# Roots of the keys and of head pair 0 taken together on ScalarE, and head pair 1 moved behind pair 0's first masks

## The edit

In layers 1 and 2 the sums of squares of K and of pair 0 are put side by side in one tile, `lead`. ScalarE takes the logarithm and then the exponential of all of them (`lead_roots`), and VectorE refines the result with one Newton step (`refine_roots`). GpSimd takes roots only for the null key, for the layer norms and for pairs from 1 on. K and V are projected ahead of the first query rows. ScalarE makes both copies of K's high half. The query rows of pair 0 are turned into two banks, one a head; ScalarE copies the first out and VectorE the second. What pair 1 needs on VectorE, TensorE and ScalarE is written at later places of pair 0's turn, and so are the two halves of V. One activation table that holds both functions is loaded by hand, with one for the experts' bias network in between.

```diff
+            def lead_sums(it):
+                n = T + 2 * TILES[it.layer]
+                link(vec.tensor_reduce(lead[:, 0, T:n]..., qsq[:, 0:TILES[it.layer]], AX_X, ALU.add))
+                vec.tensor_scalar(lead[:, 3, T:n], lead[:, 0, T:n], ..., ALU.mult, ALU.max).then_inc(q_summed, 1)
+
+            def refine_roots(it):
+                dve.wait_ge(q_rsqrt, it.count(2, 2, 1))
+                link(vec.tensor_tensor(square, root, root, ALU.mult))
+                link(vec.scalar_tensor_tensor(square, square, -0.5 / LIFT ** 2, bounded, ALU.mult, ALU.mult))
+                link(vec.scalar_tensor_tensor(refined, square, 1.5, root, ALU.add, ALU.mult))
...
+                def lead_roots(it):                     # ScalarE
+                    act.wait_ge(k_bounded, layer)
+                    act.wait_ge(q_summed, it.count(1, 1, 1))
+                    nc.scalar.activation(lead[:, 1, 0:n], lead[:, 3, 0:n], ACT.Ln).then_inc(q_rsqrt, 1)
+                    act.wait_ge(q_rsqrt, it.count(2, 1, 1))
+                    nc.scalar.activation(lead[:, 2, 0:n], lead[:, 1, 0:n], ACT.Exp, bias=lift_bias[:],
+                                         scale=-0.5).then_inc(q_rsqrt, 1)
+                def high_keys():
+                    act.wait_ge(kn2_ready, layer)
+                    nc.scalar.copy(ks[:], kn2[:].unsqueeze(2).to_broadcast([P, T, 2, DH])).then_inc(ks_high, 1)
...
+                keys_norm(layer)                        # VectorE, the lead-in
+                lead_sums(Item(layer, 0))
+                step(vec.tensor_tensor(kn[:], kv_rows(0), kscale..., ALU.mult))
+                mask_column(layer)
+                refine_roots(Item(layer, 0))
+                vec.tensor_tensor(kn2[:], kn[:], lead[:, 5, 0:T]..., ALU.mult).then_inc(kn2_ready, 1)
+                first_scaled(Item(layer, 0))
+                low_keys(layer)
+                first_high(Item(layer, 0))
+                if layer == 2:
                     pair_sum(Item(layer, 1))
-                first_queries(Item(layer, 0))
+                first_low(Item(layer, 0))
...
                 def null_sum(it):
                     if it.n == 0:
+                        dve.wait_ge(qT_done, it.count(1, 1))
+                        vec.tensor_copy(qT[0][:, 1, ...], turned(layer, second_head_turned[...])).then_inc(qT_second, 1)
                         dve.wait_ge(qT_copied, it.count(1, 1))
-                        vec.tensor_copy(qB[0][0:DH, :, ...], qT[0][0:DH, :, ...]).then_inc(qB_first, 1)
+                        vec.tensor_copy(qB[0][0:DH, 0, ...], qT[0][0:DH, 0, ...]).then_inc(qB_first, 1)
...
                 def body(before2, before, it, after, after2):      # VectorE, layer 1
-                    q_high_half(after)
+                    if not second_pair(after):
+                        q_high_half(after)
                     null_part(before)
                     mask_tile(it, 0, 0)
+                    if second_pair(after):
+                        pair_sum(after)
                     mask_tile(it, 0, 1)
                     mask_tile(it, 0, 2)
+                    first_values(it)
                     low_half(before, 1, 0)
                     mask_tile(it, 0, 3)
                     low_half(before, 1, 1)
                     mask_tile(it, 1, 0)
+                    if second_pair(after):
+                        q_high_half(after)
                     q_sum(after2)
                     mask_tile(it, 1, 1)
...
                 def short_body(before2, before, it, after, after2):  # VectorE, layer 2
                     mask_tile(before, 0, 0)
+                    if second_pair(it):
+                        q_high_half(it)
                     q_sum(after)
...
                 def body(before2, before, it, after, after2):      # TensorE, layer 1
                     score(it, 1, 0)
-                    q_turn(after)
+                    if not second_pair(after):
+                        q_turn(after)
...
                     score(it, 1, 3)
+                    if second_pair(after):
+                        q_turn(after)
...
                 def body(before2, before, it, after, after2):      # ScalarE, layer 1
                     q_copy(after2)
...
-                    qT_copy(after)
+                    if not second_pair(after):
+                        qT_copy(after)
...
                     exp(it, 1, 1)
+                    if second_pair(after):
+                        qT_copy(after)
```

More of the change, by code:

```diff
@@ L8 @@
+import math
 from contextlib import ExitStack
@@ L52 @@
 NORM_SCALE = 32.0
+LIFT = 2.0 ** 15
 N_BIAS = 4
@@ L112, in build @@
         minus_half = sb("minus_half", [P, 1])
+        lift_bias = sb("lift_bias", [P, 1])
         table_probe = sb("table_probe", [P, 1])
@@ L148, in build @@
         nkn = sb("nkn", [P, DH])
-        kss = sb("kss", [P, 3, T])
+        lead = sb("lead", [P, 6, 3 * T])
         nss = sb("nss", [P, 4])
@@ L228, in build @@
         psX16 = psX[:].bitcast(F16)
+        second_head_turned = psT[0][:].bitcast(F16)
         x_loaded = sem("x_loaded")
@@ L261, in build @@
         ks_ready = sem("ks_ready")
+        ks_high = sem("ks_high")
+        kn2_ready = sem("kn2_ready")
+        k_bounded = sem("k_bounded")
         kT_done = sem("kT_done")
@@ L294, in build @@
         qT_copied = sem("qT_copied")
+        qT_second = sem("qT_second")
         qB_first = sem("qB_first")
@@ L612, in q_squares @@
                         nc.gpsimd.tensor_tensor(qsq[:, 0:tiles], qraw[:, 0:tiles], qraw[:, 0:tiles], ALU.mult).then_inc(q_squared, 1)
-                    elif it.n == 0:
-                        rsqrt(rsq("k", layer), kss[:, 0], kss[:, 1], kss[:, 2], 1.0, 1e-24)
                 def q_rsqrt_norm(it):
-                    if not it or not norm:
+                    if not it or not norm or it.n == 0:
                         return
@@ L927, in pair_turn @@
                         for t in range(tiles):
-                            ins = pe.transpose(psX16[:, (tiles * h + t) * P:(tiles * h + t + 1) * P],
-                                               qs[:, t, h, :, :].rearrange("p c d -> p (c d)"), ident16[:])
+                            o = second_head_turned[:, t * P:(t + 1) * P] if it.n == 0 and h else \
+                                psX16[:, (tiles * h + t) * P:(tiles * h + t + 1) * P]
+                            ins = pe.transpose(o, qs[:, t, h, :, :].rearrange("p c d -> p (c d)"), ident16[:])
                     ins.then_inc(qT_done, 1)
@@ L936, in null_scores @@
                     if it.n == 0:
+                        pe.wait_ge(qT_second, layer + 1)
                         pe.wait_ge(kT_by_act, layer + 1)
@@ L955, in score @@
                         if it.n == 0:
-                            pe.wait_ge(qB_first, layer + 1)
+                            pe.wait_ge(qB_first, 2 * layer + 1)
                         else:
@@ L960, in score @@
                             pe.wait_ge(qB_copied[it.n % 2], 16 * seen)
+                    if h == 1 and t == 0 and it.n == 0:
+                        pe.wait_ge(qB_first, 2 * layer + 2)
                     await_(pe, masked, number - 2)
@@ L1027, in last_sums, with second_pair @@
                         project(layer, t, PAIRS)
+                def second_pair(it):
+                    return it is not None and it.n == 1
                 def raw_body(before2, before, it, after, after2):
@@ L1129, in _ @@
         def _(act):
+            nc.scalar.preload_act_table_set("natural_log_exp_and_others")
             act.wait_ge(pool_step, 2)
@@ L1192, in _ @@
                     if e - 1 in MLP_TURN[stage]:
+                        if e - 1 == MLP_TURN[0][0]:
+                            nc.scalar.preload_act_table_set("silu_and_others")
                         network_silu(MLP_TURN[stage].index(e - 1), stage, free_banks(e - 1))
+                if e - 1 == MLP_TURN[1][1]:
+                    nc.scalar.preload_act_table_set("natural_log_exp_and_others")
                 if e - 1 in MLP_HEADS:
@@ L1252, in lead_in @@
                     if norm:
+                        lead_roots(Item(layer, 0))
+                        high_keys()
                         pair_squares(Item(layer, 1))
@@ L1263, in qT_copy @@
                     act.wait_ge(qT_done, it.count(1, 1))
+                    if it.n == 0:
+                        nc.scalar.copy(qT[0][:, 0, 0:tiles * P].rearrange("p (t n) -> p t n", n=P),
+                                       turned(layer, psX16[:, 0:tiles * P])).then_inc(qT_copied, 1)
+                        return
                     nc.scalar.copy(qT[it.n % 2][:, :, 0:tiles * P].rearrange("p h (t n) -> p h t n", n=P),
@@ L1583, in keys_norm @@
                 dve.wait_ge(kv_squared, layer)
-                vec.tensor_reduce(kss[:, 0], ksq[:], AX_X, ALU.add).then_inc(rsq_in, 1)
-                step(vec.tensor_tensor(kn[:], kv_rows(0), kscale[:, layer, :].unsqueeze(1).to_broadcast([P, T, DH]), ALU.mult))
```

(85 more changed lines are left out.)

23 lines of the change are left out of this document (9 added, 14 removed).

## The computation

```python
x = x + _L0_cond_ref(x, cond_64, ...)      # experts
x = x + _L1_cond_ref(...)                  # layer 0: q, k as they are
x = x + _L2_cond_ref(...)                  # layer 1: normed q, k
x = x + _L3_cond_ref(...)                  # layer 2: the same

def _L2_cond_ref(x, mask, g_norm, Wq, Wkv, q_scale, k_scale, null_kv, null_attn_bias, ...):
    xn = ln(x, g_norm)                     # x: 512 x 256, 16 heads of 64
    q = (xn @ Wq).reshape(b, n, 16, 64).transpose(0, 2, 1, 3)
    k, v = split(xn @ Wkv)                 # one K and one V for all heads
    k, v = with_null_row(k, v)
    q = q / max(norm(q), 1e-12) * q_scale
    k = k / max(norm(k), 1e-12) * k_scale
    sim = einsum('bhid,bjd->bhij', q, k) * 8.0 + attn_bias
    attn = softmax(where(causal, neg, sim))
    return ln(einsum('bhij,bjd->bhid', attn, v) @ Wout, g_out)
```

## The kernel as it stood

| what | value |
|---|---|
| time, median of 3 runs | 374.76 us (371.92 to 379.08) |
| the profiled execution | 374.36 us, span 372.6 us |
| PE, PEld | 317.4 us (85%), 255.6 us (69%) |
| DVE | 300.5 us (81%) |
| ACT | 242.1 us (65%) |
| POOL | 146.9 us (39%) |
| chain of waits by engine | PE 31%, DVE 28%, ACT 16%, issue 10%, POOL 6%, DMA 6% |

### Its profile

How to read it: one execution, slowest core, us unless ns; L and a number is a source line. 1 busy time by engine, 2 the same in 40 slices (tenths; PEclk the granted TensorE clock), 3 DMA queues, 4 the chain that set the end, 5 groups by cost and what they waited for, 6 DMA issues and landing times.

```text
span 372.6 us, 9306 instructions; the slowest of 8 cores (362.1 to 372.6 us)
## 1 busy us (share of the span) xinstructions
PE 317.4 (85%) x3310; PEld 255.6 (69%) x3310; DVE 300.5 (81%) x933; ACT 242.1 (65%) x636; POOL 146.9 (39%) x208
## 2 busy tenths in 40 slices
PE   2479979697879999978978799999888977999893
PEld 1156646343858999968867489999767864888682
DVE  0286999978689999997385889999984677999964
ACT  3246554334379999997214699999985034799950
POOL 3182449146653222100165645555200347465201
PEclk9857999899999999999999699999999987899999
DMA  4749991000704544473000032532621000000000
GB/s 127 220 109 299 329 328 58 0 5 3 258 14 157 172 162 157 127 234 106 4 0 0 6 81 75 168 105 73 182 76 58 0 2 1 17 16 7 19 2 28
DMA packets 18846, 35.24 MB, mean 95 GB/s; under 512 B 3920, under 2 KB 10576, under 8 KB 17776
## 3 DMA queue, kind: packets, MB, share of 16 engines
q1 hardware_dynamic: 18224, 29.39, 26.6%
q10 hardware_dynamic: 576, 5.24, 3.9%
HBM read 31.99 MB, written 0.34 MB: 87 GB/s over the span
## 4 chain that ended last, share of the span: by engine, by line
PE 31%; DVE 28%; ACT 16%; issue 10%; POOL 6%; DMA 6%; SPq 1%; DVEq 0%; POOLq 0%; ACTq 0%
ACT over L1273 7%; PE bank L812 6%; PE bank L978 5%; ACT over L1283 4%; DVE over L1766 4%; DMA over<-in_experts_dram 3%; DVE over L1776 3%; PE bank L966 3%; PE bank L967 3%; DMA qB<-qT 3%; PE bank L839 2%; PE bank L733 2%; DVE x L1511 2%; DVE over L1403 2%; POOL rstd L543 1%
## 5 line engine op out<-in xcount | busy, mean ns | idle before, releaser
L1273 ACT ACTIVATE over<-over,nmax 128x512 f32<-128x512 f32 (+3 forms) x160 | 91.3, 574 | 4.1 <-DVE nmax L1766 4.1
L1766 DVE CUSTOM_DVE_ANT_0 over<-bank,bias_space,sn 128x512 f32<-128x512 f32 (+3 forms) x160 | 86.4, 555 | 5.6 <-PE bank L967 4.5
L1776 DVE SCALAR_TENSOR_TENSOR over<-bank,over 128x512 f16<-128x512 f32 (+1 forms) x128 | 73.6, 582 | 11.0 <-ACT over L1283 10.6
L1283 ACT ACTIVATE over<-bank 128x512 f16<-128x512 f32 (+1 forms) x128 | 65.6, 519 | 13.4 <-PE bank L978 12.5
L978 PE MATMUL bank<-ident,over 128*128 128x128 f32 x416 | 66.8, 279 | 7.0 <-DVE over L1776 5.6
L978 PEld LDWEIGHTS bank<-ident,over 128*128 128x128 f32 x416 | 48.0, 143 | 16.8 <-ACT over L1273 8.5
L966 PE MATMUL bank<-kh,qT 128*128 128x512 f16 (+3 forms) x160 | 49.3, 318 | 4.2 <-DMA qB<-qT 2.0
L967 PE MATMUL bank<-kl,qB 65*128 65x512 f16 (+3 forms) x160 | 49.6, 318 | 0.0
L647 POOL TENSOR_TENSOR qs<-qn,qs 128x512 f16<-128x512 f32 (+1 forms) x21 | 20.9, 996 | 56.8 <-DVE qs L1708 56.8
L997 PE MATMUL bank<-vh,over 128*128 128x64 f16 x416 | 41.4, 193 | 0.5 <-DVE over L1776 0.5
L999 PE MATMUL bank<-vh,over 128*128 128x64 f16 x416 | 41.4, 193 | 0.0
(11 more groups left out here) (175 smaller groups left out, 734.8 us busy)
## 6 DMA issues: line engine op xcount, KB each, us to landing
bias_space<-bias_rows SPq DMA_DIRECT2D x16, 512.0 KB, 4.5
bias_space<-in_bias_dram SPq DMA_DIRECT2D x4, 1280.0 KB, 14.5
bias_space<-in_bias_dram ACTq DMA_DIRECT2D x4, 1280.0 KB, 6.6
over<-in_experts_dram SPq DMA_DIRECT2D x10, 384.0 KB, 7.1
over<-in_L_cond_Wq_dram SPq DMA_DIRECT2D x2, 1024.0 KB, 7.7
over<-in_L_cond_Wout_dram SPq DMA_DIRECT2D x2, 1024.0 KB, 8.3
qB<-qT SPq DMA_DIRECT2D x14, 128.0 KB, 2.8
wq<-in_L_cond_Wq_dram SPq DMA_DIRECT2D x1, 1024.0 KB, 9.5
```

What stands on the lines that cost most here:

```text
L1273: nc.scalar.activation(w, w, ACT.Exp, bias=nmax[it.n % 2][:, t, h:h + 1], scale=-1.0, accum_out=rsum[it.n % 2][:, t, h:h + 1]).then_inc(ex ...
L1283: nc.scalar.activation(prh[h][:, at:at + n], psT[number % 2][:, 0:n], ACT.Copy, scale=PROB_SCALE).then_inc(prT_high, 1)
L1766: vec.tensor_tensor_reduce(pr[h][:, offs[t]:offs[t] + n], psS[number % 3][:, 0:n], bt, negd, sn[it.n % 2][:, t, h:h + 1], ALU.add, ALU.min ...
L1776: vec.scalar_tensor_tensor(prl[h][:, at:at + n], psT[number % 2][:, 0:n], PROB_SCALE, prh[h][:, at:at + n], ALU.mult, ALU.subtract).then_i ...
```

## Expected

It took layer 1's path through pair 1's late sums to pair 0's first exponential as the bound, with later pairs unable to catch up: 374.8 + 2.5 (layer 1) + 0.5 (layer 2), about 377.8 us, range 371.5 to 382.0.

## Timing with the edit

The kernel now needs 1.7% more time.

The changed kernel takes 379.82 us in the median of 4 runs (378.83 to 381.47), the kernel before 374.5 us (371.92 to 379.08, 4 runs). The ratio is 1.017, with a 95% interval of 1.0095 to 1.0244: slower by some 1.7%. The profiled execution took 378.9 us, span 377.1 us.

The account below looks back on a forecast made before the run.

Parts of the forecast that it names:

- the late first exponential: Layer 1, pair 0: ScalarE's copy of pair 2's rows waits for pair 1's scaled rows; exponential near 212.0 us, some 2.6 us late.
- The shorter lead-in: Layer 1's lead-in: with both powers off the path to pair 0's first mask, that mask comes about 2.0 us earlier.
- Layer 1 ending 2.5 us later: Layer 1: VectorE and TensorE are fully busy in later pairs, so the late start isn't made up; about 2.5 us lost.
- the other wait: Layer 1: pair 2's sums precede a pair 0 mask on VectorE; GpSimd squares those rows after pair 1's low half; no size.
- Layer 2 for 0.5 us: Layer 2, half the rows: the lead gains nothing and the same wait costs an estimated 0.5 us.
- Layer 0 and the table loads taken as even: Layer 0 and the activation table loads: neither gain nor loss counted.
- The way to no loss: VectorE fills the wait with work due anyhow and the earlier first mask's 2.0 us stays: 372.0 us; no separate chance given.

## Afterwards

### Why the prediction was right in its direction, and too small in its terms

It forecast 377.8 us, slower by under 1%, with 371.5 to 382.0 us as the range. The kernel took 379.82 us where the kernel before took 374.5 us, a ratio of 1.017 (1.0095 to 1.0244). The direction and the late first exponential were foreseen; but the two losses that it added, 2.5 and 0.5 us, measured 5.60 and 1.95 us, and the time lies inside the range because the range was wide.

**The main cause.** Pair 1's sums, high half and turned rows were written behind pair 0's first masks. Later work of the same turn hangs on them: GpSimd's power and scaling of pair 1, ScalarE's copy of pair 2, which it has to make ahead of pair 0's first exponential, and GpSimd's squares of pair 2, whose sums VectorE has to make ahead of a mask. This move is the main cause: of the 5.60 us that layer 1 lost, 3.60 went when all of pair 1's work was put back and the new roots were kept (112.41 to 108.81 us, ratio to the kernel before 1.0032, 0.9971 to 1.0092). The move alone, put into the old kernel, cost 7.6 us in layer 1 (106.81 to 114.42 us, ratio 1.0209, 1.0143 to 1.0274).

**The shorter lead-in: right.** The prediction put layer 1's first mask 2.0 us earlier. It came 1.76 us earlier, 8.17 instead of 9.93 us after the squares of K began, and so on all 8 cores to within 0.02 us. ScalarE's two short operations took 0.21 and 0.30 us, VectorE's three 0.17 us each, where GpSimd's bounds and powers had stood. The three table loads of 1.283 us each, all ahead of layer 0, stay three, and none falls in the attention layers. That agrees with the Trainium skill's page "ScalarE: Activation LUTs" (Table sets: the hidden batching unit), which names one set that holds both the logarithm and the exponential.

**The late first exponential: right, to within 0.2 us.** It was to start 2.6 us late because the copy of pair 2's rows waits for pair 1's. On all 8 cores it started at 13.06 or 13.07 us instead of 10.32, 2.74 us late, and ScalarE stood 5.34 us for pair 1's scaled rows.

**Layer 1 ending 2.5 us later: the term that was too small.** It measured 5.60 us. The step that failed took the delay of the first exponential for the delay of the layer. With only pair 1's sums put back, the first exponential came 2.86 us earlier but the layer ended just 1.38 us earlier, because the other wait came next: VectorE stood 2.27 us for the squares of pair 2. The prediction named that wait and gave it no price. With only pair 2's sums moved behind two of pair 0's masks, the layer got 0.46 us shorter; with both edits 3.03 us, more than the 1.84 us of the two taken singly. These two waits could not be priced one by one.

**What it did not see at all: TensorE at half its clock.** The projection of pair 3's query rows, which stands right ahead of pair 1's scores, took 2.8 to 3.6 us on the 8 cores instead of 1.95 us before. On the slowest cores' last chains it stands with 2.87 us after and 1.79 us before, so there it is 1.1 us of the loss. Busy time by engine (PE, PEld, DVE, ACT, POOL, with counts), granted clock and DMA in stretches of pair 0's turn and what follows, and in a last row the whole stretch at the lower clock; first the kernel before (core 3):

```profile
209.00:213.00 4.00, 4.00 (x22) 2.62 (x21) 3.51 (x15) 2.84 (x8) 2.53 (x4) 0.50 0.00 0
213.00:222.00 9.00, 8.54 (x101) 7.39 (x100) 7.32 (x24) 8.45 (x26) 4.73 (x4) 0.95 0.27 75
...
207.00:213.90 6.90, 5.80 (x35) 4.04 (x36) 6.06 (x20) 4.67 (x12) 4.23 (x5) 0.51 0.01 2
```

and the kernel after (core 1):

```profile
206.80:214.00 7.20, 3.36 (x13) 1.16 (x12) 4.07 (x16) 2.76 (x9) 5.15 (x5) 0.57 0.01 2
214.00:222.00 8.00, 6.90 (x44) 5.62 (x43) 4.54 (x14) 4.65 (x13) 4.00 (x4) 0.54 0.28 79
222.00:231.00 9.00, 8.70 (x130) 7.85 (x128) 8.30 (x27) 8.52 (x25) 4.13 (x5) 1.00 0.13 24
...
207.70:221.40 13.70, 8.91 (x46) 6.08 (x46) 7.71 (x26) 7.41 (x21) 8.55 (x9) 0.50 0.14 37
```

In both kernels the clock fell to its lower level (0.50, 1.2 GHz) near the first mask, after a lead-in in which TensorE was partly idle: before, it was busy 4.88 of 7.89 us from 199.11 to 207.0 us, after, 6.92 of 9.03 us from 198.67 to 207.7 us. What differs is how long the clock stayed there: 6.9 us before, to 213.9 us, and 13.7 us after, to 221.4 us, while the engine stood in the waits (busy 8.91 of the 13.7 us, and 3.36 of 7.20 us from 206.8 us on). Over the stretch from the squares of K to pair 1's first exponential the granted clock was 0.83 before, 0.73 after, and 0.77 with all of pair 1's work put back, in the means of the cores. The Trainium skill's page "TensorE: Matmul & The Clock Gate" (Part 1: The HAM clock gate) says that an idle array is given 1.2 GHz and a busy one 2.4. Two rows after agree: 3.36 of 7.20 us busy at 0.57, and 8.70 of 9.00 us at 1.00. From 209 to 213 us before, the clock did not follow at once: TensorE was busy 4.00 of 4.00 us, still at 0.50. No run here kept the clock up, so how much of the loss that would have spared was not tried.

**Layer 2 for 0.5 us: too small as well, and for another reason.** It measured 1.95 us. The prediction let the new lead-in gain nothing there and priced the move alone. With pair 1's work put back and the rest of the change kept, layer 2 still took 67.35 us (65.19 before); with the move alone, in the old kernel, it took 66.82 us. So either part of the change alone loses 1.6 to 2.2 us there, and the two do not add up. In the new lead-in of layer 2 pair 1's sums start 315.73 - 310.67 = 5.06 us after the squares of K, where they started 310.19 - 306.57 = 3.62 us after them, so pair 1's rows are late in either order. With the work put back that shows ahead of the first exponential (10.49 us after the squares of K, 8.69 before), in the changed kernel behind it: pair 0's turn grew from 6.2 to 7.0 us up to 7.8 to 8.4 us, and ahead of its second mask VectorE stood 1.35 us for GpSimd's squares of pair 2.

**Layer 0 and the table loads taken as even.** Layer 0 was: 93.72 and 93.78 us. The stretch ahead of it was 3.3 us shorter in the profiled execution, but the four kernels derived from the changed one, which have the same table loads, took 101.8 to 103.8 us there, the kernel before 102.5 us. It differs from execution to execution and is no effect that these runs show.

**The way to no loss** that the prediction gave, VectorE filling the wait with work due anyhow, did not come about: VectorE was busy 4.07 of 7.20 us in the stretch from layer 1's first mask on. Its price was also summed wrongly: 374.8 less 2.0 is 372.8, not 372.0 us.

What stays open: layer 1 with pair 1's work put back is still 2.0 us above the kernel before. The later sums of pair 1 (5.1 us after the squares of K against 3.65) and pair 3's rows (2.35 to 2.95 us on most cores against 1.95) point to the new lead-in and to the lower clock behind it, but no run took these apart.

### What to carry to other kernels

Before a piece of work is moved later in one engine's order, list what the other engines do with its result and where in their orders that stands: here a 0.68 us sum, written late, held up an exponential, a mask and two copies. A shorter lead-in pays only as far as the next chain through it lets it: with the powers gone from pair 0's path, pair 1's sums stood next on the path; even put back into the lead-in they came 5.1 us after the squares of K, where they had come at 3.65 us. Bringing both forward together is what follows from this; no run here did it.

### What the runs showed of the hardware that was not expected

Waits that kept TensorE partly idle went with a clock at its lower level for 13.7 us around pair 0's turn, where it had been 6.9 us, and in that time sixteen 128x128 f32 matmuls took 3.62 us at worst instead of 1.95 us. ScalarE's logarithm and exponential of a 128x12 tile took 0.21 and 0.30 us and each refining step on VectorE 0.17 us, while GpSimd's power of a 128x8 tile took 1.67 us.
